# Splitting attention weights earlier in POOL's quad, and two buffers for a stored block of the ramp

## The edit

POOL's `prep` and `prep_load` of a quad move ahead of its copy and sum, and both they and ScalarE's `prep_hi` are done one quad earlier, in quads 4 to 27 in place of 5 to 28. The block `hl12` gets a second buffer (in the place of `S3b`, which stage A uses later), each buffer has its own semaphore, ScalarE's wait for it moves from before the four hi copies to the third of them, and the store is issued by SyncE, between its loads of x, in place of POOL.

```diff
--- before.py
+++ after.py
@@ -115,7 +115,7 @@
     XC = [put(56 * p, f"a_xc{p}", [128, 7, 2, JC, 4, C], BF16) for p in range(2)]
     W1C = [put(112 + 14 * i, f"a_w1c{i}", [128, 7, 2, 4, C], BF16) for i in range(2)]
     lnf1 = [put(126 + 2 * i, f"a_lnf0{i}", [128, 512]) for i in range(4)]
-    hl12 = put(134, "a_hl12", [128, 2, 512], BF16)
+    hl12 = [put(kb, f"a_hl12_{i}", [128, 2, 512], BF16) for i, kb in enumerate((134, 176.5))]
     xring = [put(136 + 4 * i, f"a_xr{i}", [128, D]) for i in range(3)]
     w1f = put(148.5, "a_w1f", [128, 2, 2, 512])
     ws = put(156.5, "a_ws", [128, 512])
@@ -277,7 +277,7 @@
     s_b2in, s_bgin, s_gnin = sem("b2_in"), sem("bgk2_in"), sem("gnw_in")
     s_plf, s_plo, s_zwd = sem("prep_in"), sem("prep_out"), sem("zw_in")
     s_xs = [sem(f"xn_out{p}") for p in range(2)]
-    s_hlst = sem("b12_out")
+    s_hlst = [sem(f"b12_out{i}") for i in range(2)]
     Y_PAIR = {4: 0, 5: 0, 6: 1, 7: 1, 8: 2, 12: 2, 9: 3, 13: 3, 10: 4, 14: 4, 11: 5, 15: 5}
     s_ys = [sem(f"y_moved{i}") for i in range(6)]
     s_acc = [sem(f"acc_in{j}") for j in range(NJ)]
@@ -595,9 +595,9 @@
 
             lo(0, f11, flat(X[:, 0, 1, jj]), flat(X[:, 0, 0, jj]))
             lo(1, f21, flat(X[:, 1, 1, jj]), flat(X[:, 1, 0, jj]))
-            if cp > 0:
-                v.wait_ge(s_hlst, 32 * cp)
-            lo(2, f12, hl12[:, 1, :], hl12[:, 0, :])
+            if cp > 1:
+                v.wait_ge(s_hlst[cp % 2], 32 * (cp // 2))
+            lo(2, f12, hl12[cp % 2][:, 1, :], hl12[cp % 2][:, 0, :])
 
             v.wait_ge(s_bl, 4 * cp + 1)
             v.tensor_tensor(out=f11[:], in0=f12[:], in1=f11[:], op=ALU.subtract).then_inc(s_T, 1)
@@ -924,11 +924,11 @@
                 m = 4 * cp + z
                 sc.wait_ge(s_tr, m + 1)
                 act(lnf[cp % 2][z][:], pb[5 + m % 3][:], AF.Copy).then_inc(s_ev, 1)
-            if cp > 0:
-                sc.wait_ge(s_hlst, 32 * cp)
-            for z, dst in enumerate((flat(X[:, 0, 0, jj]), flat(X[:, 1, 0, jj]), hl12[:, 0, :],
+            for z, dst in enumerate((flat(X[:, 0, 0, jj]), flat(X[:, 1, 0, jj]), hl12[cp % 2][:, 0, :],
                                      flat(X[:, 2, 0, jj]))):
                 sc.wait_ge(s_ev, 4 * cp + z + 1)
+                if z == 2 and cp > 1:
+                    sc.wait_ge(s_hlst[cp % 2], 32 * (cp // 2))
                 act(dst, lnf[cp % 2][z][:], AF.Copy).then_inc(s_bh, 1)
 
         def w1_hi(w, of):
@@ -1048,15 +1048,16 @@
         x_blocks(JC + 3)
         sc.wait_ge(s_Tl, 4 * JC)
         sc.wait_ge(s_Tlp, 4 * JC)
-        sc.wait_ge(s_hlst, 64 * JC)
+        for i in range(2):
+            sc.wait_ge(s_hlst[i], 32 * JC)
         sc.wait_ge(s_tr, 8 * JC)
         for q in range(NQ):
             w, p = quads[q]
             cu3(q)
             if q + 1 < NQ:
                 c1(q + 1)
-            if PQ < q <= PQ + NA:
-                prep_hi(q - PQ - 1)
+            if PQ <= q < PQ + NA:
+                prep_hi(q - PQ)
             sc.wait_ge(s_d22, q + 1)
             act(piece(q, 4), rows4(b22[q % 2][:]), AF.Relu).then_inc(s_h22, 1)
             if q + 1 < NQ:
@@ -1250,13 +1251,6 @@
             gp.tensor_tensor(out=flat(X[:, 3, 1, jj]), in0=f21[:], in1=flat(X[:, 3, 0, jj]),
                              op=ALU.subtract).then_inc(s_Tlp, 1)
 
-        def store_b12(cp):
-            p, jj = cp // JC, cp % JC
-            j1 = 8 * p + JC + jj
-            gp.wait_ge(s_bl, 4 * cp + 3)
-            for z, dst in enumerate((xnh_d, xnl_d)):
-                gp.dma_start(out=flat(dst[:, j1, 0:4, :]), in_=hl12[:, z, :]).then_inc(s_hlst, 16)
-
         def store_x(p):
             for i, t, kh in ((0, 2 * p, 0), (1, 2 * p, 1), (2, 2 * p + 1, 1)):
                 for z, dst in enumerate((xnh_d, xnl_d)):
@@ -1339,14 +1333,11 @@
         w1_sums(0)
         for cp in range(JC):
             x_operands(cp)
-            store_b12(cp)
         gp.wait_ge(s_Tl, 2 * JC)
         store_x(0)
         for cp in range(JC, 2 * JC):
             x_operands(cp)
-            store_b12(cp)
         store_x(1)
-        gp.wait_ge(s_hlst, 64 * JC)
         for q in range(NQ):
             w, p = quads[q]
             if p == 0 and q < NQ - 4:
@@ -1360,6 +1351,10 @@
                 w2_sums(q - NQ + 2)
             if q == NQ - 1:
                 add_b2((0, 4, 1))
+            if PQ <= q < PQ + NA:
+                prep(q - PQ)
+                if q - PQ + 1 < NA:
+                    prep_load(q - PQ + 1)
             gp.wait_ge(s_r21, q + 1)
             if q > 1:
                 gp.wait_ge(s_hst2[q % 2], 16 * (q // 2))
@@ -1371,10 +1366,6 @@
             if q == PQ - 1:
                 gp.wait_ge(s_tr, 8 * JC)
                 prep_load(0)
-            elif PQ < q <= PQ + NA:
-                prep(q - PQ - 1)
-                if q - PQ < NA:
-                    prep_load(q - PQ)
 
         def gate_load():
             for p in range(2):
@@ -1459,6 +1450,13 @@
                 sy.wait_ge(s_tr, 2 * (n - 5))
             sy.dma_start(out=xring[n % 6][:], in_=x_hbm[j * C:(j + 1) * C, :]).then_inc(s_x[n % 6], 16)
 
+        def store_b12(cp):
+            p, jj = cp // JC, cp % JC
+            j1 = 8 * p + JC + jj
+            sy.wait_ge(s_bl, 4 * cp + 3)
+            for z, dst in enumerate((xnh_d, xnl_d)):
+                sy.dma_start(out=flat(dst[:, j1, 0:4, :]), in_=hl12[cp % 2][:, z, :]).then_inc(s_hlst[cp % 2], 16)
+
         def load_w1(w):
             if w > 0:
                 sy.wait_ge(s_wl, 7 * w)
@@ -1511,9 +1509,13 @@
         load_x(4)
         load_x(5)
         sy.dma_start(out=b1f[:], in_=b1_l).then_inc(s_b1in, 16)
-        for n in range(6, 16):
-            load_x(n)
-        load_w1(1)
+        for cp in range(2 * JC):
+            if cp < 5:
+                load_x(2 * cp + 6)
+                load_x(2 * cp + 7)
+            store_b12(cp)
+            if cp == 4:
+                load_w1(1)
         for q in range(NQ):
             w, p = quads[q]
             if p == 1 and w + 2 < NW:
@@ -1583,7 +1585,8 @@
             sy.wait_ge(s_xs[p], 16 * XS)
             sy.wait_ge(s_hst1[p], 16 * NW)
             sy.wait_ge(s_hst2[p], 16 * NW)
-        sy.wait_ge(s_hlst, 64 * JC)
+        for i in range(2):
+            sy.wait_ge(s_hlst[i], 32 * JC)
         sy.wait_ge(s_vl, 7 * NW)
         for i in range(2):
             sy.wait_ge(s_plob[i], 32 * PREP_B[i])
```

## The computation

```python
xn = (x - mean) / sqrt(var + 1e-5)
q, k, v, g = xn@Wq * 256**-0.5, xn@Wk, xn@Wv, xn@Wg      # split into 4 heads
gk = log_sigmoid(xn@Wgk1@Wgk2 + bgk2) / 16
S = S*exp(gk_t)[:,None] + k_t[:,None]*v_t[None,:]; o_t = q_t @ S   # scan over tokens
o = o * rsqrt(mean(o*o) + 1e-5) * g_norm_weight * g*sigmoid(g)
out = x + o@Wo + (relu(xn@w1 + b1)@w2 + b2)
```

## Where the time went without the edit

| what | value |
|---|---|
| median of 3 runs | 3291.57 us |
| the profiled execution, its own time | 3299.09 us |
| its span (slowest core; the 8 cores 3251.0 to 3297.0) | 3297.0 us |
| TensorE matmul busy | 2962.7 us (90%) |
| VectorE busy | 1602.7 us (49%) |
| ScalarE busy | 919.5 us (28%) |
| POOL busy | 643.5 us (20%) |
| 0 to 145 us (ramp): TensorE busy, granted clock | 43.18 us, 0.72 |
| 145 to 240 us (quads without split) | 95.00 us, 0.98 |
| 240 to 865 us (quads with split) | 483.72 us of 625, 0.90 |
| 970 to 1400 us (stage B) | 419.54 us of 430, 0.99 |

### Profiler output for the unedited kernel

The page is one execution under the profiler, slowest core; times in us unless marked ns, Lnnn a source line. Parts: engine busy times, 40 slices in busy tenths (PEclk is TensorE's granted clock), DMA queues, the critical chain, the costliest instruction groups (busy, mean ns, idle before and its releaser), DMA issues.

```text
span 3297.0 us, 41629 instructions; the slowest of 8 cores (3251.0 to 3297.0 us)
## 1 busy us (share of the span) xinstructions
PE 2962.7 (90%) x13056; PEld 1368.4 (42%) x13056; DVE 1602.7 (49%) x2260; ACT 919.5 (28%) x2000; POOL 643.5 (20%) x621
## 2 busy tenths in 40 slices
PE   2597878777879999999899999999999999999997
PEld 1243333333324444444444444444444444444443
DVE  6575554555676666663343334433433344333433
ACT  4443333343412121200222222222222222222222
POOL 5533333333464544511000000000000000000000
PEclk7799988898889999999999999999999999999999
DMA  3344445344568888848211333133313321342101
GB/s 119 118 139 130 137 123 155 112 137 137 165 218 219 231 224 229 229 133 257 77 57 46 111 120 107 47 103 103 103 58 122 103 96 50 104 134 96 54 30 52
DMA packets 156131, 410.89 MB, mean 125 GB/s; under 512 B 13216, under 2 KB 62368, under 8 KB 151824
## 3 DMA queue, kind: packets, MB, share of 16 engines
q1 hardware_dynamic: 127632, 310.43, 29.9%
q0 software_dynamic: 28288, 97.80, 10.3%
HBM read 292.64 MB, written 115.34 MB: 124 GB/s over the span
## 4 chain that ended last, share of the span: by engine, by line
PE 63%; DMA 11%; DVE 9%; issue 6%; ACT 5%; POOL 4%; SPq 1%; DVEq 0%; ACTq 0%; POOLq 0%
PE pb L474 6%; PE pb L472 6%; PE pb L473 6%; PE pb L407 5%; PE pb L410 5%; PE pb L409 5%; DMA b_h<-h_d 3%; PE pb L501 3%; PE pb L503 3%; PE pb L502 3%; DVE k_e L799 3%; PE pb L459 3%; PE pb L460 3%; PE pb L461 3%; PE pb L542 3%
## 5 line engine op out<-in xcount | busy, mean ns | idle before, releaser
L369 PE MATMUL pb<-a_xc,a_w1c 128*128 128x512 bf16 x896 | 360.7, 403 | 183.3 <-ACT a_b L896 131.6
L799 DVE RECIPROCAL k_e<-k_e 128x512 f32<-128x512 f32 x64 | 214.6, 3353 | 416.1 <-ACT k_e L896 416.1
L752 DVE TENSOR_TENSOR f_acc<-pb,f_acc 128x512 f32<-128x512 f32 x448 | 303.3, 689 | 221.8 <-PE pb L410 209.2
L407 PE MATMUL pb<-b_w2c,b_h 128*128 128x512 bf16 x896 | 342.9, 383 | 33.0 <-DVE f_acc L752 19.5
L372 PE MATMUL pb<-a_xc,a_w1c 128*128 128x512 bf16 x896 | 359.7, 401 | 0.0
L374 PE MATMUL pb<-a_xc,a_w1c 128*128 128x512 bf16 x896 | 358.0, 400 | 0.0
L409 PE MATMUL pb<-b_w2c,b_h 128*128 128x512 bf16 x896 | 342.6, 382 | 0.0
L410 PE MATMUL pb<-b_w2c,b_h 128*128 128x512 bf16 x896 | 342.6, 382 | 0.0
L1447 POOL DMA_DIRECT2D out<-f_acc x16 | 8.5, 532 | 1686.6 <-DVE f_acc L841 1686.6
L369 PEld LDWEIGHTS pb<-a_xc,a_w1c 128*128 128x128 bf16 x896 | 91.7, 102 | 311.5 <-issue 219.2
L873 DVE SCALAR_TENSOR_TENSOR st_S<-st_S,k_alast,pb 128x512 f32<-128x512 f32 x128 | 94.2, 746 | 230.3 <-PE pb L549 224.8
(11 more groups left out here) (218 smaller groups left out, 4943.1 us busy)
## 6 DMA issues: line engine op xcount, KB each, us to landing
b_h<-h_d SPq DMA_DIRECT2D x64, 896.0 KB, 7.8
h_d<-a_h SPq DMA_DIRECT2D x32, 1280.0 KB, 8.7
a_w1f<-w_l SPq DMA_DIRECT2D x16, 1024.0 KB, 6.0
h_d<-a_h SPq DMA_DIRECT2D x32, 512.0 KB, 6.1
b_w2f<-w_l SPq DMA_DIRECT2D x16, 1024.0 KB, 13.0
w_wvh<-wv_hi SPq DMA_DIRECT2D x32, 512.0 KB, 8.6
w_wvl<-wv_lo SPq DMA_DIRECT2D x32, 512.0 KB, 9.3
w_wgh<-wg_hi SPq DMA_DIRECT2D x32, 512.0 KB, 10.0
```

What stands on the lines that cost most here:

```text
L369: te.matmul(bank[:], W[:, i - 1, 0, k, :], X[:, i - 1, 0, :, k, :], start=(i in (1, 2, 5) and k == 0), stop=False, skip_group_check=True)
L407: te.matmul(bank[:], hh, W[:, i - 1, 0, :], start=(i in (1, 2, 5) and z == 0), stop=False, skip_group_check=True)
L752: v.tensor_tensor(out=acc[j][:, dsl], in0=b_bank(n, i)[:], in1=acc[j][:, dsl], op=ALU.add).then_inc(s_add, 1)
L799: v.reciprocal(e[:], e[:]).then_inc(s_sig3, 1)
```

## Timing with the edit

The edit saved 4.7% of the run time.

The changed kernel takes 3146.23 us, the median of 4 runs (3113.20 the lowest), beside 3291.78 us before: a ratio of 0.953, 95% interval 0.943 to 0.964. Measured once more on another occasion the ratio was 0.951 (0.942 to 0.960). Runs in which one die showed a much lower clock are left out of every ratio, but not of the medians: the three runs of each kernel that count average 3135.2 and 3288.7 us, a gain of 153.5 us. The profiled execution took 3113.20 us; its slowest core spans 3111.3 us where the one of before spans 3297.0, so this pair of traces differs by 185.7 us. It is the fastest run of the changed kernel beside one of before of 3299.09 us, so it flatters the change: the mean of the eight cores' spans fell from 3270.6 to 3102.4 us, by 168.2.

The account below looks back on a forecast made before the run. Stage A's split quads were taken as bound by the weight-load loop, the ramp by its store wait. 3291.6 - 163 (stage A) - 20 (ramp) = 3109 us; predicted 3112 us, 8 times in 10 between 3075 and 3180.

Parts of the forecast that it names:

- What bound stage A before: Stage A, 23 quads with weight splitting: a loop through the weight block's load makes each 26.2 us; 163 us to gain.
- The allowance for POOL's later copy: Stage A quads: POOL's copy behind about 4 us of split costs 1.3 us a quad, so 19.4 in all.
- The loop's own length: Stage A after the change: ScalarE's copy about 1, POOL about 4, load 9 to 11: 14 to 16 us, under 18.1.
- The ramp: Before stage A: two buffers end ScalarE's store wait; blocks 14.5 us apart come to 11 to 12, 8 x 2.5 = 20 us.
- The way to no gain: Stage A: POOL's wait for ScalarE's copy keeps quads near 26 us; only the ramp's 20 us come, 3272 us; within 2%: 0.06.

## Looking back

### Why the prediction was right, point by point

**Direction and range.** Forecast were 3112 us with a range of 3075 to 3180; measured, 3146.23 us. The forecast sum was a gain of 183 us: 163 in stage A and 20 in the ramp before it. The traced pair of executions moved by 185.7 us, but that closeness is partly luck: it is the fastest run of the changed kernel beside a long one of before. On the mean of the eight cores the traces moved by 168.2 us, and the runs that count moved by 153.5 us on average.

**What bound stage A before: right, and it is the main cause.** Stage A is 32 quads, groups of seven products, and 24 of them also split a block of weights. The forecast was that a quad with a weight split took 26.2 us and not TensorE's 18.1 because of a loop: ScalarE's bf16 copy of a weight block waits for the block's load, POOL issues that load only behind the quad's copy and sum, and ScalarE, in order, holds the evictions that TensorE needs. ScalarE waited 244.2 us for these loads before the change and 1.5 us after it, TensorE's waits for ScalarE's evictions in stage A fell from 131.6 to 14.9 us, and the quads went from 25.8 to 18.9 us each, 24 x 6.9 = 166 us of the 186. (On the mean core it was 25.2 to 18.85, 152 us of the 168: the forecast had read its 26.2 us from the slowest core, whose quads were the longest.) Three kernels between the two ends show it to be that loop. With the old order and 23 of the 24 loads left out, a quad took 21.1 us, beside 122.3 us of waits for the stores of the parts. With the new order but the load issued behind the sum it took 20.0 us, beside 71.2 us of waits for the load. With the split moved alone and the old ramp it took 19.2 us, beside 3.0 us of waits (1.6, 0.7, 0.4 and 0.3), and the kernel's ratio to the one before was 0.965.

**What the loop left out: the stores.** The forecast named the load alone. ScalarE's copy waits at the same place for the stores of the last block's parts, which POOL issued just as late. Taking the loads away brought 4.7 of the 6.9 us; the rest came only when the stores moved as well. The change moved both, so it cost the forecast nothing.

**The allowance for POOL's later copy: right in kind, a little large.** I allowed 1.3 us a quad over TensorE's 18.1 because POOL's copy of the quad now stands behind the split. Measured are 0.8 us. VectorE's waits for that copy in the quads with a split rose from 2.3 us in 3 to 10.4 us in 14, some 0.4 us a quad; that the rest of the 0.8 comes by this path is not shown. The quads still come in a long and a short one, 23.5 and 13.4 us between POOL's copies (21.9 and 14.5 without a split). A pair is then 36.9 us, 0.6 over TensorE's 36.3, and a few pairs take 2 to 3 us more.

**The loop's own length: the load was mis-sized.** Forecast was a load of 9 to 11 us in a loop of 14 to 16. The load's median to landing was 6.3 us after the change, and 5.0 us when it was issued some 8 us behind the stores in place of 0.5 us. So at most 3.9 of the 8.9 us of before go with the two stores just ahead of it. Their order is not the whole of it: with the same order a load took 8.7 us in the kernel with the split moved alone and 6.3 in the changed one, and why they differ was not settled. It cost the forecast nothing, as the loop was already shorter than TensorE's quad.

**The ramp: right in cause, and in size by some luck.** Forecast were 20 us, 8 blocks of 2.5 each, from a wait for the stored block that a second buffer takes away. ScalarE's 37.6 us of waits for that store in the first 145 us went to nothing, and POOL's first copy of a quad came 20.0 us earlier. But eight blocks have seven distances, and these shrank by -0.2 to 5.1 us: from 14.5 to 19.3 us before to 12.2, with 19.5 once in the middle and 9.4 at the end. The estimate of 11 to 12 us was worked out from no row. With two buffers and the store still issued by POOL that copy came 20.3 us earlier than before; with the store on SyncE too and the split left in its old place, 21.5. So it is the second buffer. As a time of its own it is small: the ramp's part alone measured 0.996 (0.991 to 1.001).

**The way to no gain** was that POOL, waiting in order for ScalarE's copy of the weights, would keep sums and evictions late. POOL does wait, 38.8 us in 12 waits, but for at most 4.3 us, and TensorE's idle time ahead of its stage A matmuls fell from 183.3 to 49.7 us.

**What the sum left out: the slowest core.** The median moved by 146 us where the traces moved by 186. Of these 40 us a part is the choice of the traced pair, as said above. Another is stage B, which the change leaves alone: it took from 607 to 649 us on the cores of the traced executions of these two kernels, and up to 674 on one core of the kernel with two ramp buffers and the store on POOL; stage A of the changed kernel took 643 to 658. The time is that of the slowest core, so one long stage B adds to it in full. In an execution of 3148 us the slowest core had lost 37.7 us in stage B against a core of the same die, and 10.3 in stage A. Some 9 of the 37.7 us were idle time of TensorE; the rest was matmuls at a granted clock of 0.93 over the stage in place of 0.98. Why the clock was lower on that core was not settled.

### What to carry to other kernels

A load with one buffer is a loop: from the copy that frees the buffer, over the issue, to the landing and back to the copy. Add up that loop and hold it against the pace of the engine that should bind; if it is longer, a cheap cure is to move the freeing and the issue earlier in the issuing engine's order, before a second buffer is bought. An engine that is busy 28% of the time can still stop a kernel, when one wait in its in-order stream stands ahead of evictions that the matmuls need. Look for a second wait at the same place, here the stores of the last block, before calling the first one the whole cost. And read a load's time to landing together with what was issued on its queue just before it.

### What the runs showed of the hardware that was not expected

Part of the gain is TensorE's clock. These are the stretches from 300 to 600 us of the kernel before: busy us of each engine (x instructions), granted clock, DMA share, GB/s.

```profile
300.00:600.00 300.00, 230.30 (x973) 98.59 (x974) 164.43 (x196) 111.10 (x182) 111.12 (x96) 0.89 0.43 131
```

and of the changed kernel:

```profile
300.00:600.00 300.00, 291.40 (x1337) 130.47 (x1336) 216.58 (x264) 153.84 (x250) 141.17 (x128) 0.99 0.63 181
```

Busy time per matmul fell from 230.30 / 973 = 0.237 us to 291.40 / 1337 = 0.218. A quad has 84 matmuls, so 84 x 0.019 = 1.6 of its 6.9 us are clock and the rest is idle time; the forecast took both together from the rows. Between 250 and 850 us TensorE stood idle 24 times in the kernel before, for 2.7 to 11.2 us. Behind 17 of these gaps the matmuls ran at the lower of the clock's two levels (1.2 and 2.4 GHz) for 2.9 to 5.9 us, one every 0.43 us in place of 0.22; behind the other seven they did not. One of the 17:

```profile
612.65 0.59 PE L369 MATMUL pb<-a_xc,a_w1c 128*128 128x512 bf16 x1 [4.90 <-ACT a_b L896]
...
616.48 0.38 PE L372 MATMUL pb<-a_xc,a_w1c 128*128 128x512 bf16 x1
```

The Trainium skill, "TensorE: Matmul & The Clock Gate", Part 1, says that the throttled state is the default and that activity releases it. The traces agree for these gaps, 0.89 with them and 0.99 without. This rule alone does not account for cores 2 and 3 of the kernel with one load: from 350 to 400 us, without a gap on either, the granted clock was 0.81.

A POOL load of 512 KB took 3.5 us to land at best. With two stores of 256 KB issued just ahead of it the median was 8.9 us before the change and 6.3 after it. The Trainium skill, "DMA: Bandwidth & Descriptors", in "Anatomy of one DMA — SWDGE (gpsimd) path", gives 2.0 us plus bytes over 436 GB/s for one such transfer, which is an estimated 3.2 us here. The shortest landings, 3.5 to 3.8 us, come near it; the medians under load do not, and for them the measured 5.0, 6.3 and 8.9 us stand.
